# Five patch buffers in place of four in a depthwise convolution stage, with separate semaphores for patch and halo

## The edit

The ring has five buffers. The strip `edge` is gone: the last column is loaded straight to its place in the window, which is cleared beforehand. Each buffer has two semaphores, one raised by the patch and one by the six halo transfers. The copies below and beside wait for the patch alone; the matmuls wait for the halo. SyncE issues the last row and the last column right behind the patch; ScalarE issues the two corner blocks, then copies below for the pair two ahead, then issues the two corner ends. To make room, 176 columns of a channel are kept on chip in place of 192, and 1392 are stored in the first stage.

```diff
-X_SLOTS, STAGE_SLOTS = 4, 4
+X_SLOTS, STAGE_SLOTS = 5, 4
+BESIDE_LAST_COL = slice(BESIDE_AT + LAST_COL.start, BESIDE_AT + LAST_COL.stop)
-KEPT = 192
+KEPT = 176
...
-        x_in = [sem(f"x_loaded{i}") for i in range(X_SLOTS)]
+        patch_in = [sem(f"patch_loaded{i}") for i in range(X_SLOTS)]
+        halo_in = [sem(f"halo_loaded{i}") for i in range(X_SLOTS)]
...
-        X_LOADS = 16 * 7
-
-        def load_halo(queue, p):
-
-            s, across = p % X_SLOTS, len(TOP) // 2
+        HALO_LOADS = 16 * 6
+
+        def wait_cleared(engine, p):
+
+            if p < X_SLOTS // 2:
+                engine.wait_ge(cleared, p + 1)
+            elif p < X_SLOTS:
+                engine.wait_ge(cleared_pool, p + 1 - X_SLOTS // 2)
+
+        def load_corner(queue, p):
+
+            s = p % X_SLOTS
             for h in range(2):
                 queue.dma_start(x_rows[CORNER_AT:QUAD:CORNER_STEP, s, h * GRID:(h + 1) * GRID - 1, 0:GRID_ROW - N],
                              x[p, CORNER_FROM:len(TOP), h].rearrange("o (y q) -> o y q", q=GRID_ROW)[:, 1:, N:]
-                             ).then_inc(x_in[s], 16)
-            queue.dma_start(x_ring[CORNER_LAST_ROW, s, :, DOWN:COLS - N], x_last_row[p, across - 2:across, :, N:]).then_inc(x_in[s], 16)
-            queue.dma_start(x_rows[CORNER_LAST_COL, s, :, GRID_ROW - N:], x_last_col[p, SIDE:]).then_inc(x_in[s], 16)
-            queue.dma_start(x_ring[LAST_ROW, s, :, DOWN:], x_last_row[p]).then_inc(x_in[s], 16)
-            queue.dma_start(edge[LAST_COL, s], x_last_col[p, 0:SIDE]).then_inc(x_in[s], 16)
+                             ).then_inc(halo_in[s], 16)
+
+        def load_corner_ends(queue, p):
+
+            s, across = p % X_SLOTS, len(TOP) // 2
+            queue.dma_start(x_ring[CORNER_LAST_ROW, s, :, DOWN:COLS - N], x_last_row[p, across - 2:across, :, N:]).then_inc(halo_in[s], 16)
+            queue.dma_start(x_rows[CORNER_LAST_COL, s, :, GRID_ROW - N:], x_last_col[p, SIDE:]).then_inc(halo_in[s], 16)
+
+        def load_last(queue, p):
+
+            s = p % X_SLOTS
+            queue.dma_start(x_ring[LAST_ROW, s, :, DOWN:], x_last_row[p]).then_inc(halo_in[s], 16)
+            queue.dma_start(x_rows[BESIDE_LAST_COL, s, :, GRID_ROW - N:], x_last_col[p, 0:SIDE]).then_inc(halo_in[s], 16)
...
                 if p + X_SLOTS < PAIRS:
                     sp.wait_ge(conv_done, p + 1)
                     load_patch(p + X_SLOTS)
+                    load_last(sp, p + X_SLOTS)
                 sp.wait_ge(conv_kept, p + 1)
...
                 pe.wait_ge(beside_copied, p + 1)
-                pe.wait_ge(edge_copied, p + 1)
+                pe.wait_ge(halo_in[s], HALO_LOADS * (p // X_SLOTS + 1))
...
-            def copy_edge(p):
+            def copy_below(p):
                 if p >= AHEAD + 1:
                     pool.wait_ge(kept_copied, p - AHEAD)
-                pool.wait_ge(x_in[p % X_SLOTS], X_LOADS * (p // X_SLOTS + 1))
-                nc.gpsimd.tensor_copy(x_rows[BESIDE_AT:P, p % X_SLOTS, :, GRID_ROW - N:],
-                                      edge[:, p % X_SLOTS]).then_inc(edge_copied, 1)
+                wait_cleared(pool, p)
+                pool.wait_ge(patch_in[p % X_SLOTS], 16 * (p // X_SLOTS + 1))
...
             def copy_below(p):
-                act.wait_ge(x_in[p % X_SLOTS], X_LOADS * (p // X_SLOTS + 1))
+                wait_cleared(act, p)
+                act.wait_ge(patch_in[p % X_SLOTS], 16 * (p // X_SLOTS + 1))
...
             for p in range(PAIRS):
-                if p + AHEAD < PAIRS:
-                    copy_below(p + AHEAD)
                 act.wait_ge(conv_done, p + 1)
...
                 if p + X_SLOTS < PAIRS:
-                    load_halo(act, p + X_SLOTS)
+                    load_corner(act, p + X_SLOTS)
+                if p + AHEAD < PAIRS:
+                    copy_below(p + AHEAD)
+                if p + X_SLOTS < PAIRS:
+                    load_corner_ends(act, p + X_SLOTS)
...
             def copy_beside(p):
                 s = p % X_SLOTS
-                dve.wait_ge(x_in[s], X_LOADS * (p // X_SLOTS + 1))
+                dve.wait_ge(patch_in[s], 16 * (p // X_SLOTS + 1))
```

More of the change, by code:

```diff
@@ L130 @@
 X_SIZE = X_SLOTS * 2 * COLS
-EDGE_SIZE = X_SLOTS * 2 * GRID_ROW
 KEPT_SIZE = KEPT_FIRST * KEPT
@@ L135 @@
 LATE_AT = PROD_SIZE + MIXED
-KEPT_AT = TAPS_SIZE + X_SIZE + EDGE_SIZE + PLACE // 2
+KEPT_AT = TAPS_SIZE + X_SIZE + PLACE // 2
 ARENA = max(KEPT_AT + KEPT_SIZE, LATE_AT + LATE_SLOTS * PIECE)
@@ L167, in build @@
         x_rows = x_all.rearrange("p (s y q) -> p s y q", s=X_SLOTS, q=GRID_ROW)
-        EDGE_AT = TAPS_SIZE + X_SIZE
-        edge = arena[0:QUAD, EDGE_AT:EDGE_AT + EDGE_SIZE].rearrange("p (s y n) -> p s y n", s=X_SLOTS, n=N)
-        place = arena[:, EDGE_AT + EDGE_SIZE:KEPT_AT].bitcast(bf16).rearrange("p (i k) -> p i k", k=P)
+        place = arena[:, TAPS_SIZE + X_SIZE:KEPT_AT].bitcast(bf16).rearrange("p (i k) -> p i k", k=P)
         kept_first = arena[:, KEPT_AT:KEPT_AT + KEPT_SIZE].rearrange("p (c q) -> p c q", q=KEPT)
@@ L275, in build @@
         placed, placed_act, placed_dve = sem("placed"), sem("placed_kept_by_act"), sem("placed_kept_by_dve")
-        x_in = [sem(f"x_loaded{i}") for i in range(X_SLOTS)]
+        patch_in = [sem(f"patch_loaded{i}") for i in range(X_SLOTS)]
+        halo_in = [sem(f"halo_loaded{i}") for i in range(X_SLOTS)]
         cleared, cleared_pool, below_copied = sem("outside_cleared"), sem("outside_cleared_by_pool"), sem("below_copied")
         below_copied_pool = sem("below_copied_by_pool")
-        beside_copied, edge_copied = sem("beside_copied"), sem("edge_copied")
+        beside_copied = sem("beside_copied")
         conv_done, conv_kept, conv_measured = sem("conv_done"), sem("conv_kept"), sem("conv_measured")
@@ L313, in load_patch @@
             def load_patch(p):
-                sp.dma_start(x_ring[BASE_AT:BESIDE_AT, p % X_SLOTS], x[p]).then_inc(x_in[p % X_SLOTS], 16)
+                sp.dma_start(x_ring[BASE_AT:BESIDE_AT, p % X_SLOTS], x[p]).then_inc(patch_in[p % X_SLOTS], 16)
             sp.dma_start(tap_rows, taps).then_inc(taps_in, 16)
@@ L323, in _ @@
             for p in range(X_SLOTS):
[L324 to L328, removed]
+                wait_cleared(sp, p)
+                load_corner(sp, p)
+                load_corner_ends(sp, p)
+                load_last(sp, p)
             with nc.allow_non_contiguous_dma(reason="small parameters, once"):
@@ L498, in _ @@
                 nc.gpsimd.memset(x_ring[0:QUAD, i], 0.0)
-                nc.gpsimd.memset(edge[:, i], 0.0).then_inc(cleared_pool, 1)
+                nc.gpsimd.memset(x_rows[BESIDE_AT:P, i, :, GRID_ROW - N:], 0.0).then_inc(cleared_pool, 1)
+                pool.wait_ge(cleared_pool, i + 1 - X_SLOTS // 2)
             nc.gpsimd.memset(ident[:, :], 0.0).then_inc(ident_cleared, 1)
@@ L517, in _ @@
             for p in range(AHEAD):
-                copy_edge(p)
-                pool.wait_ge(edge_copied, p + 1)
+                copy_below(p)
                 pool.wait_ge(below_copied_pool, p + 1)
@@ L522, in _ @@
                 if p + AHEAD < PAIRS:
-                    copy_edge(p + AHEAD)
-                    pool.wait_ge(edge_copied, p + AHEAD + 1)
+                    copy_below(p + AHEAD)
                     pool.wait_ge(below_copied_pool, p + AHEAD + 1)
@@ L629, in _ @@
                 nc.vector.memset(x_ring[0:QUAD, i], 0.0)
-                nc.vector.memset(edge[:, i], 0.0).then_inc(cleared, 1)
+                nc.vector.memset(x_rows[BESIDE_AT:P, i, :, GRID_ROW - N:], 0.0).then_inc(cleared, 1)
             nc.vector.memset(ones[:, :], 1.0)
```

## The program it belongs to

```python
N, C, H, W = (32, 256, 56, 56);  COUT = 256;  E = 4;  D = 64
residual = x
y = conv_general_dilated(x, dw_w, (1, 1), padding=((1, 1), (1, 1)), feature_group_count=C)   # depthwise 3x3
y = relu(batchnorm(y, bn1_scale, bn1_bias))          # statistics over n, h, w
q = einsum('nchw,dc->ndhw', y, proj_w) + proj_b
dist2 = |q|^2 + |prototypes|^2 - 2 * q.prototypes
weights = softmax(-|gamma| * dist2, axis=experts)
expert_out = einsum('nchw,eoc->neohw', y, expert_w)
mixed = einsum('neohw,nehw->nohw', expert_out, weights)
out = relu(batchnorm(mixed, bn2_scale, bn2_bias) + residual)
```

## Baseline

| what | before |
|---|---|
| median of three timed runs | 1423.63 us (1421.87 to 1424.78) |
| profiled execution, its own time | 1427.45 us |
| span of the slowest core (core 5) | 1425.6 us |
| spans of all cores | 1399.7 to 1425.6 us |
| PE, DVE, ACT, POOL busy, share of the span | 75%, 80%, 49%, 33% |
| data moved by this core | 345.36 MB, mean 242 GB/s |

### Its profile

How to read it: one execution, slowest core, us unless ns; L and a number is a source line. 1 busy time by engine, 2 the same in 40 slices (tenths; PEclk the granted TensorE clock), 3 DMA queues, 4 the chain that set the end, 5 groups by cost and what they waited for, 6 DMA issues and landing times.

```text
span 1425.6 us, 18109 instructions; the slowest of 8 cores (1399.7 to 1425.6 us)
## 1 busy us (share of the span) xinstructions
PE 1062.7 (75%) x6344; PEld 751.2 (53%) x6344; DVE 1136.2 (80%) x1961; ACT 695.8 (49%) x744; POOL 473.0 (33%) x404
## 2 busy tenths in 40 slices
PE   3566667666567666766769999979999889989156
PEld 1222223223222222232268998979999889978133
DVE  5777667777667786777758888898888988898997
ACT  2554445545445555555555555535555445545015
POOL 5455456646555556565600000000000000000376
PEclk9988888888878988799889999999999999999668
DMA  5988888888888888898869888745655555544528
GB/s 150 313 296 286 266 270 304 306 283 303 259 269 288 296 303 290 283 308 303 282 209 271 236 251 244 255 158 180 211 185 197 185 174 193 177 152 144 203 71 335
DMA packets 96025, 345.36 MB, mean 242 GB/s; under 512 B 15232, under 2 KB 42048, under 8 KB 87744
## 3 DMA queue, kind: packets, MB, share of 16 engines
q1 hardware_dynamic: 79568, 335.24, 69.8%
q10 hardware_dynamic: 16368, 8.97, 3.1%
HBM read 228.56 MB, written 115.61 MB: 241 GB/s over the span
## 4 chain that ended last, share of the span: by engine, by line
DMA 32%; DVE 32%; ACTq 14%; ACT 7%; PE 4%; issue 4%; POOL 3%; POOLq 2%; SPq 0%; DVEq 0%
DMA taps_x_kept_then_mixture<-in_x_last_col 29%; DVE taps_x_kept_then_mixture L763 11%; DVE taps_x_kept_then_mixture L757 7%; ACTq L301 6%; PE psum L464 4%; ACTq L306 4%; ACT n_conv_then_y_then_x_own L564 3%; DVE q_norm L748 3%; DMA n_conv_then_y_then_x_own<-conv_scratch 3%; ACTq L305 2%; DVE stats L734 2%; ACT exps L595 2%; POOLq L154 2%; DVE exp_total_inverse L755 1%; DVE distances L750 1%
## 5 line engine op out<-in xcount | busy, mean ns | idle before, releaser
L432 PE MATMUL psum<-taps_x_kept_then_mixture 128*64 128x392 f32 x2048 | 451.8, 595 | 241.8 <-POOL taps_x_kept_then_mixture L512 214.8
L464 PE MATMUL psum<-xperts_projection_linear,n_conv_then_y_then_x_own 128*128 128x196 f32 x3136 | 552.5, 336 | 47.0 <-ACT n_conv_then_y_then_x_own L581 46.8
L464 PEld LDWEIGHTS psum<-xperts_projection_linear,n_conv_then_y_then_x_own 128*128 128x128 f32 x3136 | 526.7, 193 | 72.6 <-ACT n_conv_then_y_then_x_own L581 67.8
L432 PEld LDWEIGHTS psum<-taps_x_kept_then_mixture 128*64 128x64 f32 x2048 | 188.4, 162 | 465.2 <-ACT n_conv_then_y_then_x_own L564 262.3
L686 DVE BATCH_NORM_STATS2 ept_and_stats_then_x_own<-n_conv_then_y_then_x_own 128x6 f32<-128x392 f32 x512 | 252.3, 555 | 125.9 <-ACT n_conv_then_y_then_x_own L564 125.3
L542 ACT ACTIVATE taps_x_kept_then_mixture<-taps_x_kept_then_mixture 16x1344 f32<-16x1344 f32 x128 | 169.3, 1323 | 348.1 <-DMA taps_x_kept_then_mixture<-in_x_last_col 308.0
L648 DVE COPY taps_x_kept_then_mixture<-taps_x_kept_then_mixture 32x2688 f32<-32x2688 f32 x128 | 224.5, 1755 | 64.2 <-DMA taps_x_kept_then_mixture<-in_x_last_col 61.4
L534 POOL TENSOR_TENSOR ept_and_stats_then_x_own<-ept_and_stats_then_x_own,affine 128x1568 f32<-128x1568 f32 x4 | 38.1, 9554 | 635.8 <-DVE affine L711 623.1
L581 ACT ACTIVATE n_conv_then_y_then_x_own<-n_conv_then_y_then_x_own,affine 128x1024 f32<-128x1024 f32 (+1 forms) x198 | 232.1, 1220 | 12.1 <-DMA n_conv_then_y_then_x_own<-conv_scratch 11.9
L510 POOL COPY taps_x_kept_then_mixture<-taps_x_kept_then_mixture 32x448 f32<-32x448 f32 x128 | 163.1, 1274 | 220.8 <-DMA taps_x_kept_then_mixture<-in_x_last_col 219.5
L512 POOL COPY taps_x_kept_then_mixture<-taps_x_kept_then_mixture 16x1344 f32<-16x1344 f32 x128 | 193.4, 1511 | 7.5
(11 more groups left out here) (108 smaller groups left out, 410.5 us busy)
## 6 DMA issues: line engine op xcount, KB each, us to landing
taps_x_kept_then_mixture<-in_x SPq DMA_DIRECT2D x128, 784.0 KB
conv_scratch<-n_conv_then_y_then_x_own SPq DMA_DIRECT2D x128, 688.0 KB, 5.2
n_conv_then_y_then_x_own<-conv_scratch SPq DMA_DIRECT2D x85, 1024.0 KB, 6.5
out<-taps_x_kept_then_mixture SPq DMA_DIRECT2D x16, 784.0 KB, 4.0
n_conv_then_y_then_x_own<-conv_of_last_columns SPq DMA_DIRECT2D x12, 1024.0 KB, 5.7
conv_of_last_columns<-taps_x_kept_then_mixture SPq DMA_DIRECT2D x11, 768.0 KB, 10.4
ept_and_stats_then_x_own<-in_x_own SPq DMA_DIRECT2D x7, 784.0 KB, 7.3
taps_x_kept_then_mixture<-in_x ACTq DMA_DIRECT2D x248, 18.0 KB
```

What stands on the lines that cost most here:

```text
L432: done = nc.tensor.matmul(psum[p % 2][h * POS:(h + 1) * POS, j * BANK:j * BANK + SUB], taps_at[:, block % 2, 2 * (p % BLOCK_PAIRS) + h, :] ...
L464: done = nc.tensor.matmul(unit_psum(u)[:, t, 0:COLUMNS], y[:, u % CV_SLOTS, g, t * P:(t + 1) * P], weights[:, g, :], start=g == 0, stop=g ...
```

## Measured

The kernel now needs 2.5% less time.

The changed kernel takes 1385.87 us (median of 4 runs, 1385.78 to 1388.16); the kernel before, on the same chip, 1422.75 us. The ratio is 0.9752, with a 95% interval of 0.9719 to 0.9785. The slowest core of the profiled execution spans 1384.0 us (core 7), where it was 1425.6 us, and the cores lie closer together: 1372.2 to 1384.0 us against 1399.7 to 1425.6 us. The median of the eight cores went from 1405.4 to 1375.8 us, 29.5 us less; the other 12 us of the 41.6 us between the slowest cores are the narrower spread. Some executions of any kernel run slower, with the cores of one die at a lower granted clock; the ratios leave these out, so that they can differ a little from the quotient of two medians.

What follows compares the result with a forecast made beforehand. The prediction took a halo-wait loop over two pairs to bound the convolution stage, with transfers left afterwards: 5.4 to 5.1 us a pair, a gain near 39 us less a few for the clock, later stages unchanged: 1388 us, range 1355 to 1418.

Steps and rivals of the forecast that it cites:

- the best stretch of the kernel before: Convolution stage: transfers ran at 306 GB/s with DMA engines at 0.90; there a pair takes 5.2 us, a gain of 26 us.
- 664 us: Convolution stage's length at 306 GB/s, 5.2 us a pair, a gain of 26 us.
- 651 us: Convolution stage's length with the waits gone, at some 312 GB/s and 5.1 us a pair, a gain near 39 us.
- the 688 KB of its sum: Convolution stage: one term of a pair's transfers, 784 + 688 + about 70 KB, given as 1.58 MB.
- The clock: TensorE clock: a lower one may lose a few us of the gain near 39 us.
- one loop: Convolution stage: halo transfer about 8 us, then 3 to 4 us of issues and copies, closing every 11 to 12 us, two pairs.
- The rival of the forecast: Halo transfer's 8 us is memory queueing; deeper prefetch lengthens transfers, extra issues delay SyncE's store: 1430 us; slower had chance 0.08.

## Afterwards

### Why the prediction was right in its number and incomplete in its reason

- **The time.** 1388 us was forecast and 1385.87 us measured, beside 1422.75 us before. The main cause is that both things that held the convolution stage, ScalarE's copies waiting for the small halo transfers and ScalarE's sequencer busy with six issues a pair, gave way together, so that the stage is bound by its transfers: on the slowest core 5.18 us a pair in place of 5.45. That it is bound by them was shown by loading half of each patch: a pair fell to 4.10 us, and the kernel to 1251.9 us. That it is their bytes and not their time on the way was shown by the changed kernel with four buffers: one pair of lead less, 5.21 us a pair.

- **Where the bound would lie.** The forecast took the rate from the best stretch of the kernel before, 306 GB/s, and set 312 GB/s, 5.1 us a pair and 39 us of gain in the stage. (Its 664 us and 651 us come out with 696 KB stored a pair, not with the 688 KB of its sum.) The changed kernel moved 310 GB/s from 200 to 600 us on its slowest core; the last matmul of the stage starts 37.1 us sooner. The later stages stayed as they were, within 4.5 us. On the median core of the profiled executions the whole gain is 29.5 us; the slowest core gained more, since the cores now lie within 12 us where it was 26 us, which the forecast did not speak of.

- **The clock.** A few microseconds were to be lost to a lower TensorE clock. They were not: the granted share was 0.88 from 200 to 400 us, where it had been 0.86 and 0.84.

- **The step that failed: what held the kernel before.** The forecast named one loop, the halo transfer awaited by copies two pairs later, and held that separate semaphores and a fifth buffer take it apart. That two of the six issues move from ScalarE to SyncE was mentioned and given no weight. The runs show two bounds of nearly the same length, and removing one lets the other take over. The second is ScalarE's sequencer, which starts a copy, a move of the result out of PSUM and six transfer issues in order: the issues alone took 4.49 us of a pair's 5.45 in the kernel before. With the fifth buffer alone the kernel took 1413.8 us beside 1417.0 us (ratio 0.9993, 0.9951 to 1.0035), no gain: the wait for the halo fell from 61% to 36% of the chain of waits, and the issues filled its place. (For the room this kernel stores 24 KB more a pair, 1.5% of its bytes; that alone is too little to hide a gain of 37 us in 1423 us.) With the whole change but the two issues put back on ScalarE it took 1414.4 us beside 1417.0 us, no gain either; that sequencer was issuing for 93% of the time, and no transfer was left in the chain. That the number came out so well all the same is in part luck: the change happened to hold the moved issues, and without them no kernel that was run gained anything.

- **And the other way round.** With the two issues moved to SyncE and nothing else changed, the kernel took 1434.2 us beside 1427.5 us: ScalarE's issues fell to 50% of the time, but the wait for the last column made 71% of the chain. So the moved issues need something of the rest of the change beside them. Two forms of it are enough, both with ScalarE copying behind its move and two of its issues, and with the last column loaded straight to its place: five buffers with copies that wait for everything took 1380.0 us beside 1417.0 us (ratio 0.974), four buffers with separate semaphores for patch and halo 1393.8 us beside 1426.1 us (0.9765). Whether it takes the extra lead (the time between the issue of a pair's transfers and the copies that wait for them) that these two share, or their order and the missing strip would do, no run shows. A like order by itself, the copy behind the move and all six issues, took 1446.0 us beside 1426.1 us.

- **Six issues in another form.** Cutting two of ScalarE's four small transfers in half, for six issues of the same bytes, took 1398.2 us beside 1427.5 us (0.9826, 0.9772 to 0.988), where putting the last row and column back lost all the gain. That interval just touches the one of the whole change, 0.9719 to 0.9785, so a part of the gain is probably lost, no more. In both the sequencer was issuing for 93% of the time, on all eight cores; one issue took 0.78 to 0.81 us on average in the first, and in the second 0.80 to 0.82 us on seven cores and 0.85 us on the slowest. So with six issues the sequencer is full, whatever they carry; why one form costs 0.8% and the other 2.5% is not shown. The last column is written in pieces of 128 bytes, and the queue of the kernel with the issues back moved 29,028 packets in its 8.89 MB, where the same queue of the kernel before moved 16,368 in 8.97 MB.

- The Trainium skill, DMA: Bandwidth & Descriptors, section Issuing engines are not separate DMA queues, says that starting transfers from several engines saves only the sequencer time of starting them, "which is usually small relative to the DMA itself". The trace agrees for a single transfer: in the kernel before, one issue of ScalarE takes 0.6 to 1.1 us by the medians of its lines, and a halo transfer about 8 us in the chain. Yet six of them add up to 4.49 us of each 5.45 us pair on ScalarE's sequencer, and that sum is what the move made smaller.

- **The rival of the forecast**, 1430 us by queueing alone, had one part right: the transfers take longer. The store's landing went from 5.2 to 16.1 us, and a patch lands after 17.8 us with five buffers and 14.1 us with four. It costs nothing while the lead covers it. With four buffers the kernel does as well within the intervals, so the fifth buffer bought longer transfers and no measurable time.

- **Left open.** Whether the moved issues with ScalarE's new order and the strip gone would do with neither a fifth buffer nor separate semaphores was not run, nor the moved issues with a fifth buffer in ScalarE's old order.

### What to carry to other kernels

When a chain of waits shows a transfer for most of a stage, sum the issue rows of the engine that starts it before adding buffers. An engine that both computes and issues starts its instructions one after the other; here its issues took 82% of the time, and they were the next bound, so close behind the first that removing the first gained nothing. Put issues on an engine that computes nothing, and test each part of such a change with the others in place and by itself, since two bounds of like length make a single part look worthless. Read a chain together with the rate: a transfer made 61% of it in the kernel before at 289 GB/s, and 97% in a form of the changed kernel (copies that wait for everything) at 315 GB/s, where the transfers themselves were the limit.

### What the runs showed of the hardware

- **The issue of a transfer has no fixed length.** In the changed kernel SyncE's issue of the last row, right behind the 784 KB patch, took (minimum, median, maximum ns):

```profile
L320 SPq DMA_DIRECT2D taps_x_kept_then_mixture<-in_x_last_row x128: 676/2255/4319, 9.0 to 659.1; - x128
```

  With four buffers its median was 682 ns. SyncE was issuing for 379.5 of 400 us with five buffers and 202.4 us with four, at nearly the same speed of the kernel, so that on SyncE such long issues cost nothing measurable. ScalarE's issues of the corner blocks, in the kernel with the two issues back, took:

```profile
L307 ACTq DMA_DIRECT2D taps_x_kept_then_mixture<-in_x x246: 645/662/7060, 25.1 to 702.4; - x123
```

  The one of 7.06 us starts at 54.50 us, and ScalarE then stands idle 7.58 us before its next copy, which starts at 63.39 us. From 200 to 600 us that kernel's ScalarE has 17 to 29 issues over 1.5 us on each core, 42 to 76 us together, and the core with most of them is the slowest; the kernel before has at most one. What an issue is held up by stays open: in the kernel with the issues back the patch lands after 8.7 us and ScalarE's issues are long, and in the changed kernel with four buffers it lands after 14.1 us, and of the 618 issues of ScalarE and SyncE in 400 us one is over 1.5 us.

- **GpSimd's copy took twice as long when it started with VectorE's.** In the changed kernel both wait for the patch alone, and the timeline (start us, us, then engine and line) shows:

```profile
405.41 1.55 DVE L663 COPY taps_x_kept_then_mixture<-taps_x_kept_then_mixture 32x2688 f32<-32x2688 f32 x1 [1.27 <-DMA taps_x_kept_then_mixture<-in_x]
...
405.51 2.62 POOL L526 COPY taps_x_kept_then_mixture<-taps_x_kept_then_mixture 16x1344 f32<-16x1344 f32 x1 [2.12 <-DMA taps_x_kept_then_mixture<-in_x]
```

  In the kernel before the same copy took 1.30 us where VectorE's was not running, and its mean went from 1511 to 2556 ns. The Trainium skill, SBUF — State Buffer, section Who interferes with whom, says that a VectorE copy in a two-port mode and GpSimd exclude each other for a whole instruction. The row agrees: VectorE ends at 406.96 us, and GpSimd at 408.13 us, which is 1.17 us later, a little less than the copy takes alone. The matmuls wait 199 us in all for this copy, where it was 215 us before; as the transfers set the pace, the longer copy probably costs nothing, but no run tried it by itself.
